# A graph layer's edge loop: row-by-row fetches for seven slots in eight chunks in place of three in four

## The edit

A round has eight chunks in place of four, and seven of them have a slot fetched row by row in place of three of four. A step fetches 7 x 64 / 8 = 56 rows on each queue. The chunks left at the end form a short round with 3 such slots; in the first eight chunks five have one. The loops of all engines that went by four chunks go by eight.

```diff
...
 CUT = 16
-ROUND_OF = 4
-OWN_A_ROUND = 3
+ROUND_OF = 8
+OWN_A_ROUND = 7
+FIRST_OWN = (1, 3, 5, 6, 7)
+BY_STEPS = 256
 HALF = 64
...
     ROUNDS = T // ROUND_OF
-    OWN = ROUNDS * OWN_A_ROUND
+    REST = T - 2 - ROUNDS * ROUND_OF
+    OWN = (ROUNDS + 1) * OWN_A_ROUND
     ROW_BYTES = 4 * W
-    assert T % ROUND_OF == 1 and 2 * HALF == P and OWN <= P
+    assert 0 < REST < OWN_A_ROUND and 2 * HALF == P and OWN <= P
     assert E == QP * QT * PIECE and RUN == T * CHUNK and T % 2 == 1 and N == KT * P and KT % (2 * GROUP) == 0
...
-        own_sp = sb("own_sp", [1, 2 * P], I32)
+        own_sp = sb("own_sp", [1, OWN_A_ROUND * HALF], I32)
-        own_f = sb("own_f", [P, ROUNDS, OWN_A_ROUND])
+        own_f = sb("own_f", [P, ROUNDS + 1, OWN_A_ROUND])
...
-        def fourwise(eng, n, step, lagging=None, lag=1, after=0):
-
-
-            def halved_turn(what):
-                return lambda t, r, turn: what(t, r % 2, 2 * turn + r // 2, r, turn)
-
-            pairwise(eng, n, halved_turn(step), lagging and halved_turn(lagging), lag, after, 4)
+        def roundwise(eng, n, step, lagging=None, lag=1, after=0):
+
+
+            def in_twos(what):
+                return lambda t, r, turn: what(t, r % 2, ROUND_OF // 2 * turn + r // 2, r, turn)
+
+            pairwise(eng, n, in_twos(step), lagging and in_twos(lagging), lag, after, ROUND_OF)
...
-            if isinstance(t, int) and (t == 2 or t >= T - 1):
+            if isinstance(t, int) and (t < ROUND_OF and t not in FIRST_OWN or t >= T - 1):
                 return None
...
-            even = 2 * CHUNK - 1
             if r % 2:
-                return (CHUNK - 1) * (2 * turn + (r + 1) // 2)
-            if r == 2:
-                return even * turn + 2 * CHUNK
-            return even * turn + CHUNK + (0 if isinstance(t, int) and t == 0 else 1)
+                return (CHUNK - 1) * (ROUND_OF // 2 * turn + (r + 1) // 2)
+            if isinstance(t, int) and t < ROUND_OF:
+                return CHUNK * (t // 2 + 1) - sum(c <= t and c % 2 == 0 for c in FIRST_OWN)
+            return ((CHUNK - 1) * ROUND_OF // 2 + 1) * turn + (CHUNK - 1) * (r // 2 + 1) + 3
+
+        def slice_of(step, i, q):
+
+
+            lo, hi = step * A_STEP + i * (A_STEP // 2), step * A_STEP + (i + 1) * (A_STEP // 2)
+            if isinstance(q, int) and q == 0:
+                lo = max(lo, BY_STEPS)
+            if isinstance(q, int) and q == ROUNDS:
+                hi = min(hi, REST * HALF)
+            return lo, hi - lo
...
             sp.wait_ge(own_out, 16)
-            sp.dma_start(own_sp[0:1, :].rearrange("p (j i) -> p j i", i=P), own_ids[None, 0:OWN_A_ROUND:2, :]).then_inc(own_sp_in, 16)
+            sp.dma_start(own_sp[0:1, 0:2 * P].rearrange("p (j i) -> p j i", i=P), own_ids[None, 0:4:2, :]).then_inc(own_sp_in, 16)
             for i in range(TABS):
...
                     fetch(start, (at + i) // P * 2, (at + i) % P)
-            load_own(1)
+            load_own(0)
...
                 load_chunk(t, b, before, r, turn)
-                if isinstance(t, int) and not ROUND_OF <= t < T - 1:
+                if isinstance(t, int) and not BY_STEPS // HALF <= t < T - 1:
                     return
-                if r == 0:
-                    sp.wait_ge(own_sp_in, 16 * (turn + 1))
+                if r == 0 or isinstance(t, int) and t == BY_STEPS // HALF:
+                    sp.wait_ge(own_sp_in, 16 * (turn + 2))
                     sp.sem_inc(sp_past, 1)
-                for at in (r * A_STEP, r * A_STEP + A_STEP // 2):
-                    starts = pick(at, A_STEP // 2)
-                    if at + A_STEP // 2 == OWN_A_ROUND * HALF and not (isinstance(t, int) and t == T - 2):
+                for i in range(2):
+                    at, size = slice_of(r, i, turn)
+                    if size <= 0:
+                        continue
+                    starts = pick(at, size)
+                    if r == ROUND_OF - 1 and i:
                         load_own(turn + 1)
-                    for start, (j, run) in zip(starts, places(at, A_STEP // 2)):
+                    for start, (j, run) in zip(starts, places(at, size)):
                         fetch(start, j, run)
-            fourwise(sp, T, load_and_fetch, store_running, lag=2, after=2)
+            roundwise(sp, T, load_and_fetch, store_running, lag=2, after=5)
             store_running(T, T % 2, T // 2)
...
-            fourwise(pool, T, gather_and_seed, after=2)
+            roundwise(pool, T, gather_and_seed, after=2)
...
                     return
-                step, q = (r - 1) % ROUND_OF, turn + 1 if r else turn
-                if step == 0:
-                    act.wait_ge(own_act_in, 16 * q)
+                step, q = (r + 3) % ROUND_OF, turn + (r + 3) // ROUND_OF
+                if step == 0 or isinstance(t, int) and t == 1:
+                    act.wait_ge(own_act_in, 16 * (q + 1))
                     act.sem_inc(act_past, 1)
-                for at in (step * A_STEP, step * A_STEP + A_STEP // 2):
-                    starts = pick(at, A_STEP // 2)
-                    if at + A_STEP // 2 == OWN_A_ROUND * HALF and not (isinstance(t, int) and t == T - 5):
+                for i in range(2):
+                    at, size = slice_of(step, i, q)
+                    if size <= 0:
+                        continue
+                    starts = pick(at, size)
+                    if step == ROUND_OF - 1 and i:
                         load_own(q + 1)
-                    for start, (j, run) in zip(starts, places(at, A_STEP // 2)):
+                    for start, (j, run) in zip(starts, places(at, size)):
                         fetch(start, j, HALF + run)
...
             act.wait_ge(own_out, 16)
-            load_own(1)
+            load_own(0)
             for i in range(TABS):
                 act.wait_ge(table_out[i], 16 * len(range(i, NG, TABS)))
-            fourwise(act, STEPS, weights, empty_and_fetch, after=6)
+            roundwise(act, STEPS, weights, empty_and_fetch, after=8)
...
-                dve.tensor_copy(own_f[:, :, :], src_all[:, 0:ROUNDS * ROUND_OF * CHUNK].rearrange("p (q c) -> p q c", q=ROUNDS)[:, :, 2 * CHUNK - 1::CHUNK]).then_inc(own_picked, 1)
+                at = (ROUNDS * ROUND_OF + 2) * CHUNK - 1
+                dve.memset(own_f[:, ROUNDS, REST:OWN_A_ROUND], 0.0)
+                dve.tensor_copy(own_f[:, ROUNDS, 0:REST], src_all[:, at:at + (REST - 1) * CHUNK + 1:CHUNK])
+                dve.tensor_copy(own_f[:, 0:ROUNDS, :], src_all[:, 0:ROUNDS * ROUND_OF * CHUNK].rearrange("p (q c) -> p q c", q=ROUNDS)[:, :, 2 * CHUNK - 1::CHUNK]).then_inc(own_picked, 1)
...
                 elif n < CHUNK:
-                    dve.wait_ge(rows_in[src_b], 16 * (gathered(t, r, turn) - CHUNK + CUT))
+                    dve.wait_ge(rows_in[src_b], 16 * (gathered(t, r, turn) - (CHUNK - 1) + CUT))
                 else:
...
                     for half in range(2):
-                        dve.wait_ge(own_in[own_j][half], 16 * HALF * (turn + 1 if own_j != 1 else turn))
+                        dve.wait_ge(own_in[own_j][half], 16 * HALF * (turn + 1 if own_j + 1 in FIRST_OWN else turn))
                     dve.tensor_tensor(att_t[:, :, g:n], att_t[:, :, g:n], own_h[:, :, HD:HW], ALU.add)
...
-            fourwise(dve, STEPS, chunk, after=2)
+            roundwise(dve, STEPS, chunk, after=2)
             at_end = CHUNK - CUT
...
```

## The program it belongs to

```python
h = relu(layernorm(x))                      # x: 12500 nodes x 128
h = (h @ W_node.T).reshape(nodes, 4, 32)    # 4 heads
e = (edge_attr @ W_edge.T).reshape(edges, 4, 32)   # 400000 edges, sorted by dst
att = sum(concat([h[src], h[dst], e]) * a)  # one score a head and edge
att = where(att > 0, att, 0.2 * att)
m = maximum(segment_max(att, dst), 0)
ex = exp(att - m[dst])
denom = segment_sum(ex, dst) + (edges - deg) * exp(-m)
out = x + segment_sum(ex / denom[dst] * h[src], dst)
```

## Baseline

| what | value |
|---|---|
| time, median of three | 4227.41 us |
| the profiled execution's own time, and its span | 4229.0 us, 4226.6 us |
| busy: GpSimd (POOL) | 3162.0 us, 75% of the span |
| busy: VectorE (DVE) | 2334.2 us, 55% |
| busy: ScalarE (ACT) | 1297.9 us, 31% |
| busy: TensorE (PE) | 784.0 us, 19%, granted clock 0.509 |
| DMA | 602.25 MB, 142 GB/s over the span |
| rows fetched one by one | 6016 on SyncE's queue, 5760 on ScalarE's, 0.5 KB each |
| chain that ended last | POOL 44%, issue 23%, DMA 12%, ACTq 7%, SPq 7%, DVE 5% |

### One profiled run, no edit

How to read it: one execution, slowest core, us unless ns; L and a number is a source line. 1 busy time by engine, 2 the same in 40 slices (tenths; PEclk the granted TensorE clock), 3 DMA queues, 4 the chain that set the end, 5 groups by cost and what they waited for, 6 DMA issues and landing times.

```text
span 4226.6 us, 43637 instructions
## 1 busy us (share of the span) xinstructions
PE 784.0 (19%) x3577; PEld 765.8 (18%) x3577; DVE 2334.2 (55%) x3208; ACT 1297.9 (31%) x927; POOL 3162.0 (75%) x3343
## 2 busy tenths in 40 slices
PE   4202121212121212121212121111121121212110
PEld 4202121212121212121212121111121121212110
DVE  7115555556565656565656565656565555555553
ACT  3202333333232333232323232323232323233320
POOL 6777777777777777777777777777777777777757
PEclk7555555555555555555555555555555555555555
DMA  7404444444444444444444444454545454545444
GB/s 206 151 11 140 132 156 133 149 140 152 138 153 137 150 141 146 143 144 147 145 145 145 145 136 154 132 158 132 158 132 158 132 158 132 157 133 157 132 143 144
DMA packets 245762, 602.25 MB, mean 142 GB/s; under 512 B 129213, under 2 KB 153884, under 8 KB 228652
## 3 DMA queue, kind: packets, MB, share of 16 engines
q1 hardware_dynamic: 125560, 371.43, 24.6%
q0 software_dynamic: 108160, 224.91, 21.0%
q10 hardware_dynamic: 11700, 3.09, 0.4%
HBM read 361.50 MB, written 237.62 MB: 142 GB/s over the span
## 4 chain that ended last, share of the span: by engine, by line
POOL 44%; issue 23%; DMA 12%; ACTq 7%; SPq 7%; DVE 5%; PE 2%; ACT 1%; POOLq 0%; DVEq 0%
POOL rows L477 41%; DMA rows<-table,src_c 6%; DMA src_c<-in_src 5%; ACTq L677 5%; SPq L405 4%; POOL seeds L480 2%; ACTq L671 1%; POOL dump L477 1%; SPq L399 1%; PE banks L572 1%; DVE xn L840 1%; SPq L432 1%; PE banks L565 1%; DMA dump<-running,last_idx 0%; DVE top L903 0%
## 5 line engine op out<-in xcount | busy, mean ns | idle before, releaser
L477 POOL DMA_INDIRECT rows<-table,src_c x3033 | 2866.4, 945 | 931.3 <-issue 908.4
L611 PE MATMUL banks<-wscore,feat_c 128*128 128x8 f32 x3250 | 714.4, 362 | 3192.2 <-DVE banks L985 3170.5
L611 PEld LDWEIGHTS banks<-wscore,feat_c 128*128 128x128 f32 x3250 | 702.6, 331 | 3204.2 <-DVE banks L985 3013.6
L903 DVE TENSOR_TENSOR_SCAN sums<-fade_w,banks 128x3432 f32<-128x3432 f32 (+1 forms) x126 | 913.4, 7249 | 4.3
L686 ACT ACTIVATE expd<-expo 128x100 f32<-128x100 f32 (+1 forms) x126 | 36.0, 286 | 2462.5 <-DVE expo L970 2462.5
L702 ACT ACTIVATE dump<-sums 128x3300 f32<-128x3300 f32 (+1 forms) x126 | 774.0, 6143 | 0.3 <-DVE sums L903 0.3
L985 DVE TENSOR_TENSOR banks<-rows,banks 128x3300 f32<-128x3300 f32 (+2 forms) x126 | 743.7, 5903 | 0.0
L954 DVE TENSOR_TENSOR att<-att,own 128x4 f32<-128x4 f32 x92 | 15.5, 169 | 1070.9 <-DMA rows<-table,src_c 1070.9
L694 ACT ACTIVATE fade_w<-fade 128x3432 f32<-128x3432 f32 (+1 forms) x126 | 383.3, 3042 | 81.3 <-DVE fade L979 81.3
L955 DVE TENSOR_TENSOR att<-att,rows 128x100 f32<-128x100 f32 (+2 forms) x126 | 40.9, 324 | 396.7 <-DMA rows<-table,src_c 396.6
L477 POOL DMA_INDIRECT dump<-running,last_idx x98 | 99.9, 1020 | 31.7 <-issue 28.3
(11 more groups left out here) (147 smaller groups left out, 782.3 us busy)
## 6 DMA issues: line engine op xcount, KB each, us to landing
running<-dump SPq DMA_DIRECT2D x124, 1700.0 KB
feat_c<-in_feats SPq DMA_DIRECT2D x125, 832.0 KB
own<-table SPq DMA_DIRECT2D x6016, 0.5 KB
own<-table ACTq DMA_DIRECT2D x5760, 0.5 KB
rows<-table,src_c POOLq DMA_INDIRECT x3033, 2.5
rows<-in_x SPq DMA_DIRECT2D x21, 448.0 KB, 3.9
table<-tab SPq DMA_DIRECT2D x14, 462.0 KB, 5.2
out<-fade_w SPq DMA_DIRECT2D x14, 448.0 KB, 4.6
```

What stands on the lines that cost most here:

```text
L477: return pool.indirect_dma_start(to, None, rows_of, bass.IndirectOffsetOnAxis(ap=idx, axis=0))
L611: last = pe.matmul(banks[:, 7, SCORES + i * 2 * H:SCORES + (i + 1) * 2 * H], feat_c[:, b, i, :], wscore[:, :, :].rearrange("p a h -> p (a ...
L903: return dve.tensor_tensor_scan(dst_ap, factors, plus, 0.0, ALU.mult, combine)
```

## Forecast, written ahead of the run

GpSimd's gathers were taken to bound the chunk loop: 14 fewer at 1.252 us take 17.5 us off 4227 us, the added fetches fitting in spare queue time. Most of it arriving gave 4211 us, range 4207 to 4240.

## Measured

Change in run time: +0.23%.

The changed kernel took 4235.8 us (median of 13 runs, 4233.24 to 4239.26) beside 4226.6 us for the kernel before: ratio 1.0023, 95% interval 1.0014 to 1.0032. It is slower by 9.2 us, where most of 17.5 us were forecast to come off (4211 us).

The account below looks back on a forecast made before the run.

Parts of the forecast that it names:

- 14 gathers fewer: GpSimd's chunk loop: 3019 gathers in place of 3033, at 1.252 us each, take 17.5 us off the engine setting the end.
- Eight more rows: SyncE's and ScalarE's fetch queues: 56 rows a chunk in place of 48 cost 2.9 us more, 0.36 us a row.
- 6.7 to 8.7 us spare on both queues: SyncE had 6.7 us spare before its store, ScalarE 8.7 us before the next exponential; both hold the added 2.9 us.
- SyncE's load of the chunk numbers stays in time and GpSimd never waits: Chunk loop, only implied: everything else in a chunk hides behind 24 or 25 gathers, about 30 us.
- The strongest way to the other side: New loops: SyncE's and ScalarE's returns make chunk numbers some 3 us late in 14 turns; about 4252 us; slower 0.20.

## Looking back

### Why the prediction was wrong

The main cause: all rows fetched one by one, from both queues, run on one of the 16 DMA engines. The trace does not name a packet's engine, but in the changed kernel exactly 8 of the 128 packets of a later load come late in 96 of 110 loads, and no two of the 13568 row packets overlap by more than 12 ns. With 112 of them a chunk in place of 96, that engine's sixteenth of the load of the next chunk's row numbers lands on average 3.3 us (up to 5.7) after the other fifteen, where it was 0.2 us before, and GpSimd, which had run without a gap, stands still 39 times for 27 us in all. With the same kernel and only half of those rows fetched (the others left out), the queues as busy as ever, the time is 4208.8 us; with the numbers loaded two chunks earlier and every row fetched, 4210.2 us; and in the kernel before, one load a chunk of 127 rows more, which lies on one engine, costs 38.6 us against the same load with 128 rows, which does not.

- That 14 gathers fewer take 17.5 us off the engine that sets the end was right. Wherever GpSimd no longer waited, 16 to 19 us came (4210.2 beside 4226.6, 4208.8 beside 4227.5).
- Eight more rows were to cost 2.9 us of each queue's time, with 6.7 to 8.7 us spare on both queues. The price was right (20.5 us for 56 rows on SyncE's queue, 17.2 to 17.7 for 48). The spare time was read from one chunk each: in the chunk behind SyncE's loop return, one of every four, the kernel before had none, as its store left 0.2 us after the last row (lines below the list). For the queues the conclusion holds even so: a queue kept busy for 21.1 us or more in each chunk, with half the rows, cost nothing. But this is the step that failed, because it took issuing for the whole price of a row. It costs DMA time as well, and on one engine. From a row's issue to the end of its packet the median was 1.5 us on SyncE's queue and 1.2 on ScalarE's before, and 3.4 and 3.5 after. The fastest twentieth of SyncE's rows took at most 0.9 us before and 1.6 after, which reads as an engine that had caught up within each chunk and now hardly does.
- From this it followed, unsaid, that SyncE's load of the chunk numbers stays in time and GpSimd never waits. The load did leave in time; the spare time was used up in its landing. Between the last increment and the gather, less the 0.8 us that are always taken, there had been 0.4 us at the least and 1.6 in the mean ahead of the chunk behind SyncE's loop return, and 4 to 6 in the mean ahead of the others; a lateness of 3 to 5 us uses that up.
- The strongest way to the other side gave 4252 us, by returns of the SyncE and ScalarE loops that meet ahead of the first chunk of each round of eight and make the chunk numbers 3 us late there. It named the right thing to be late and the right engine to stand still, for a wrong reason. A loop over eight with the 48 rows of before took 4225.9 us beside 4226.6 and had no wait. Of the 27 us, 10.6 lie ahead of those first chunks, in waits of 0.76 us and not 3; the rest is ahead of chunks that follow no return of SyncE.

SyncE in the kernel before, behind its loop's return (start us, us, what): the last rows of the chunk, and the store right after them:

```profile
2192.63 8.07 SPq L405 DMA_DIRECT2D own<-table  x24
2200.92 0.39 SPq L432 DMA_DIRECT2D running<-dump  x1
```

The measured 4235.8 us still lies inside the stated range of 4207 to 4240 us, but that is luck: no term of the prediction leads there.

What decided it was in the trace of before, unread: the fastest quarter of the single rows landed within 1 us of its issue, the slowest quarter took some 3 us and more, and the mean load of all 16 engines, 0.46, hid it.

### What to carry to other kernels

Here the single-row transfers of both queues all fell on the same DMA engine, and a mean share of DMA time over 16 engines did not show it. Before more of them are added, compare the sixteen increments of an ordinary load: when one comes late, what waits for that load is late with it. Either put the small transfers into shapes that spread (128 rows cost nothing here where 127 cost 38.6 us), or load ahead by a buffer what the bottleneck waits for: four buffers of chunk numbers turned +9 us into -16 us.

### What the runs showed of the hardware that was not expected

- A load of 127 partitions x 528 bytes a chunk, over 120 chunks, cost 38.6 us more than one of 128 partitions. The Trainium skill, "DMA: Bandwidth & Descriptors", section "Why a DMA increments its semaphore by 16 and not by 1", gives 127 partitions as an example of a load on one engine; the two runs agree with it.
- Between single rows, a gather's packet of 8 rows takes far longer than elsewhere. In the changed kernel at 2066 us, four rows of each queue, taken in turn, filled 0.42 us and the gather's packet behind them 1.22 us, 1.64 us a gather where GpSimd issues one each 1.25 us; the median of all gather packets is 0.26 us. Gather packets of 0.8 us or more went from 597 to 1397 between 400 and 4000 us of the two kernels, and in seven of eight of the latter no single row starts, as it would be on one shared engine. Why such a packet takes that long stays open.
- Seventeen per cent more rows turned a mean lateness of 0.2 us into 3.3, which suggests that the engine had little room left; its load by itself was not measured.
- In the kernel before, the chunk-number load right behind the store of 1.7 MB lands in 6.1 to 6.5 us (medians by place in the round), and in 2.3 us where SyncE's loop return lies between them.
